# Written-out start and end orders, reordered first loads and four x2 buffers in a two-layer transformer kernel

## What was changed

The common step list now runs only for `s` from 5 to 13. All that comes before and after it is written out call by call, with an order of its own for each engine. The step list itself is ordered anew as well, the stages have other PSUM banks, and `freed` takes one reader and a range of batches.

```diff
-LAG = 6
-STEPS = B + LAG
+FIRST, LAST = 5, 14
...
-        x2 = [sb(f"x2_{i}", [P, D]) for i in range(2)]
+        x2 = [sb(f"x2_{i}", [P, D]) for i in range(4)]
...
-            for s in range(STEPS):
+            for s in range(FIRST, LAST):
                 step(s, s % 2)
...
             sp.dma_start(col[:, :], cols).then_inc(c_in, 16)
             sp.dma_start(x0[0][:, :], x[0]).then_inc(x_in[0], 16)
             sp.dma_start(A0.ctx[0][:, :, :], ctxT[0]).then_inc(A0.ctx_in[0], 16)
+            w_part(2 * KC * D, 3 * KC * D, wv_in)
+            w_part(0, 2 * KC * D, w0_in)
             sp.dma_start(row[:, :], rows.partition_broadcast(P)).then_inc(row_in, 16)
-            sp.dma_start(w_sb[:, 0:2 * KC * D], weights[:, 0:2 * KC * D]).then_inc(w0_in, 16)
-            sp.dma_start(w_sb[:, 2 * KC * D:ATT_W], weights[:, 2 * KC * D:ATT_W]).then_inc(wv_in, 16)
-            sp.dma_start(rhs_raw[:, :, :], rhsT).then_inc(r_in, 16)
+            sp.dma_start(x0[1][:, :], x[1]).then_inc(x_in[1], 16)
+            sp.dma_start(A0.ctx[1][:, :, :], ctxT[1]).then_inc(A0.ctx_in[1], 16)
...
+            load_ctx(0, 0, A1)
+            load_mask(0, 0)
+            load_mask(1, 1)
+            load_w1()
+            load_wo()
+            load_rel()
+            value_blocks(0, 0)
+            load_ctx(2, 0, A0)
+            load_x(2, 0)
+            load_b2()
+            load_experts()
+            value_blocks(1, 1)
+            load_mask(2, 0)
+            load_ctx(3, 1, A0)
+            load_rhs()
...
             run(sp, step)
...
```

On ACT, `gates()` (the tanh of the gates) moves behind the first batch's normalisation. On DVE, `rhs_levels` moves behind the residual of batch 1, and `rhs_taken` behind the shared expert of batch 1. PE's written-out start, and its end, are these in their first and last calls:

```diff
+            norm_t(0, 0, A0.norm)
+            qk(0, 0, A0)
+            vproj(0, 0, A0)
+            scores0(0, 0, 0)
+            scores0(0, 0, 1)
+            scores0(0, 0, 2)
+            scores0(0, 0, 3)
+            pe.wait_ge(A0.t_ready, 1)
+            norm_t(1, 1, A0.norm)
+            qk(1, 1, A0)
+            weights_t0(0, 0, 0)
...
             run(pe, step)
...
+            weighted1(15, 1, 3)
+            pe.wait_ge(A1.pt_done, 61)
+            q_t(14, 0)
+            gathered_t(15, 1)
+            pe.wait_ge(A1.pt_done, 63)
+            q_mm(14, 0)
+            out_t(15, 1, A1)
+            out_proj(15, 1, A1)
+            pe.wait_ge(qt_done, 15)
+            q_t(15, 1)
+            pe.wait_ge(qy_ready, 15)
+            q_mm(15, 1)
```

More of the change, by code:

```diff
@@ L258, in upto, with freed @@
                 eng.wait_ge(s, n)
[L260 to L265, removed]
+        def freed(eng, b, lo, hi, s, d, per=1, k=None):
+            if lo <= b < hi:
+                upto(eng, s, b + d, per, k)
         def at_first(eng, s, b):
@@ new lines, in _ @@
+            rstd(1, 1, A0.norm)
+            add_bo(0, 0)
+            subtract0(0, 0, 0)
+            subtract0(0, 0, 1)
+            rstd(0, 0, FN)
+            subtract0(1, 1, 0)
+            bias_mask(0, 0, 0)
+            rounding(0, 0)
+            softplus(0, 0)
+            activation_root(0, 0)
+            bias_mask(0, 0, 1)
+            add_bo(1, 1)
+            rstd(2, 0, A0.norm)
+            subtract0(1, 1, 1)
+            bias_mask(0, 0, 2)
+            rstd(0, 0, A1.norm)
+            rstd(1, 1, FN)
@@ new lines, in _ @@
+            subtract0(2, 0, 0)
+            rounding(1, 1)
+            subtract0(2, 0, 1)
+            softplus(1, 1)
+            activation_root(1, 1)
+            subtract1(0, 0, 0)
+            add_bo(2, 0)
+            bias_mask(0, 0, 3)
+            subtract1(0, 0, 1)
+            rstd(3, 1, A0.norm)
+            mask_values(1, 1)
+            subtract1(0, 0, 2)
+            bias_mask(1, 1, 0)
+            subtract1(0, 0, 3)
+            bias_mask(1, 1, 1)
+            rstd(1, 1, A1.norm)
@@ new lines, in _ @@
+            bias_mask(1, 1, 2)
+            bias_mask(1, 1, 3)
+            mask_values(2, 0)
+            rstd(2, 0, FN)
+            subtract1(1, 1, 0)
+            rounding(2, 0)
+            softplus(2, 0)
+            activation_root(2, 0)
+            subtract1(1, 1, 1)
+            subtract0(3, 1, 0)
+            subtract1(1, 1, 2)
+            rstd(0, 0, QN)
+            subtract1(1, 1, 3)
+            subtract0(3, 1, 1)
+            rstd(4, 0, A0.norm)
+            bias_mask(2, 0, 0)
+            add_bo(3, 1)
@@ new lines, in _ @@
+            run(pool, step)
+            bias_mask(11, 1, 1)
+            bias_mask(11, 1, 2)
+            bias_mask(11, 1, 3)
+            rstd(11, 1, A1.norm)
+            rstd(12, 0, FN)
+            rstd(14, 0, A0.norm)
+            final(9, 1)
+            rounding(12, 0)
+            softplus(12, 0)
+            add_bo(13, 1)
+            activation_root(12, 0)
+            subtract1(11, 1, 0)
+            rstd(10, 0, QN)
+            subtract1(11, 1, 1)
+            subtract0(13, 1, 0)
+            mask_values(12, 0)
@@ new lines, in _ @@
+            subtract1(11, 1, 2)
+            subtract1(11, 1, 3)
+            subtract0(13, 1, 1)
+            rstd(12, 0, A1.norm)
+            rstd(15, 1, A0.norm)
+            final(10, 0)
+            bias_mask(12, 0, 0)
+            rstd(13, 1, FN)
+            bias_mask(12, 0, 1)
+            bias_mask(12, 0, 2)
+            rounding(13, 1)
+            softplus(13, 1)
+            activation_root(13, 1)
+            bias_mask(12, 0, 3)
+            subtract1(12, 0, 0)
+            subtract0(14, 0, 0)
@@ new lines, in _ @@
+            subtract1(12, 0, 1)
+            subtract0(14, 0, 1)
+            mask_values(13, 1)
+            subtract1(12, 0, 2)
+            rstd(11, 1, QN)
+            subtract1(12, 0, 3)
+            bias_mask(13, 1, 0)
+            rstd(13, 1, A1.norm)
+            bias_mask(13, 1, 1)
+            add_bo(14, 0)
+            bias_mask(13, 1, 2)
+            rstd(14, 0, FN)
+            bias_mask(13, 1, 3)
+            mask_values(14, 0)
+            rounding(14, 0)
+            softplus(14, 0)
@@ new lines, in _ @@
+            activation_root(14, 0)
+            final(11, 1)
+            subtract1(13, 1, 0)
+            subtract1(13, 1, 1)
+            subtract0(15, 1, 0)
+            rstd(12, 0, QN)
+            subtract0(15, 1, 1)
+            subtract1(13, 1, 2)
+            bias_mask(14, 0, 0)
+            subtract1(13, 1, 3)
+            rstd(14, 0, A1.norm)
+            add_bo(15, 1)
+            bias_mask(14, 0, 1)
+            rstd(15, 1, FN)
+            bias_mask(14, 0, 2)
+            bias_mask(14, 0, 3)
@@ new lines, in _ @@
+            rounding(15, 1)
+            mask_values(15, 1)
+            softplus(15, 1)
+            activation_root(15, 1)
+            final(12, 0)
+            subtract1(14, 0, 0)
+            subtract1(14, 0, 1)
+            rstd(13, 1, QN)
+            subtract1(14, 0, 2)
+            subtract1(14, 0, 3)
+            rstd(15, 1, A1.norm)
+            bias_mask(15, 1, 0)
+            bias_mask(15, 1, 1)
+            bias_mask(15, 1, 2)
+            final(13, 1)
+            bias_mask(15, 1, 3)
@@ L518, in _ @@
+            rstd(14, 0, QN)
+            subtract1(15, 1, 0)
+            subtract1(15, 1, 1)
+            subtract1(15, 1, 2)
+            subtract1(15, 1, 3)
+            final(14, 0)
+            rstd(15, 1, QN)
+            final(15, 1)
         @block.scalar
@@ new lines, in _ @@
+            ot_out(0, 0, A0)
+            qk_out0(1, 1)
+            normalise(0, 0, FN)
+            xt_out(0, 0, FN)
+            softplus_exp(0, 0)
+            softplus_log(0, 0)
+            exps0(1, 1, 0)
+            silu_table()
+            silus(0, 0, 0)
+            silus(0, 0, 1)
+            cft_out(0, 0)
+            silus(0, 0, 2)
+            exp_and_log_table()
+            exps0(1, 1, 1)
+            pt_out0(1, 1, 0)
+            normalise(2, 0, A0.norm)
+            pt_out0(1, 1, 1)
@@ new lines, in _ @@
+            xt_out(2, 0, A0.norm)
+            normalise(0, 0, A1.norm)
+            ot_out(1, 1, A0)
+            xt_out(0, 0, A1.norm)
+            qk_out0(2, 0)
+            v_out1(0, 0)
+            normalise(1, 1, FN)
+            qk_out1(0, 0)
+            xt_out(1, 1, FN)
+            softplus_exp(1, 1)
+            softplus_log(1, 1)
+            exps0(2, 0, 0)
+            silu_table()
+            silus(1, 1, 0)
+            pt_out0(2, 0, 0)
+            silus(1, 1, 1)
+            cft_out(1, 1)
@@ new lines, in _ @@
+            silus(1, 1, 2)
+            exp_and_log_table()
+            exps1(0, 0, 0)
+            exps1(0, 0, 1)
+            exps0(2, 0, 1)
+            v_out1(1, 1)
+            pt_out0(2, 0, 1)
+            normalise(3, 1, A0.norm)
+            exps1(0, 0, 2)
+            pt_out1(0, 0, 0)
+            xt_out(3, 1, A0.norm)
+            pt_out1(0, 0, 1)
+            exps1(0, 0, 3)
+            pt_out1(0, 0, 2)
+            ot_out(2, 0, A0)
+            normalise(1, 1, A1.norm)
+            pt_out1(0, 0, 3)
@@ new lines, in _ @@
+            xt_out(1, 1, A1.norm)
+            oc_out(0, 0)
+            qk_out0(3, 1)
+            qk_out1(1, 1)
+            normalise(2, 0, FN)
+            xt_out(2, 0, FN)
+            ot_out(0, 0, A1)
```

(482 more changed lines are left out.)

627 lines of the change are left out of this document (483 added, 144 removed).

## The computation

```python
x = x + tanh(g_xattn[0]) * L0_xattn(layernorm(x), ctx)        # 16 heads, window of 16 keys
x = x + tanh(g_ffn[0])   * L0_ffn(layernorm(x))               # shared expert + top 2 of 8
x = x + tanh(g_xattn[1]) * L1_xattn(layernorm(x), ctx, mask)  # 16 heads, relative bias
x = x + tanh(g_ffn[1])   * L1_ffn(layernorm(x))               # int8-rounded matmul with rhs
```

## Where the time went without the edit

| What | Value |
|---|---|
| Time, median of 3 runs | 472.51 us (472.48 to 473.43) |
| Profiled execution: own time, span | 472.06 us, 470.1 us |
| Instructions in the profile | 13,242 |
| PE busy | 428.2 us, 91% of the span |
| PE weight loads (beside the matmuls) | 381.4 us, 81% |
| DVE / ACT / POOL busy | 294.6 / 345.4 / 319.2 us |
| Mean granted TensorE clock | 0.968 |
| HBM read / written | 12.70 / 2.10 MB |

### Its profile

One profiled execution on the slowest core, in us unless ns is written; L12 is line 12 of the kernel. 1 busy time (PEld: TensorE's weight loads), 2 busy tenths in 40 slices (PEclk: granted clock), 3 DMA queues, 4 the chain that ended last, 5 costly groups with the idle time before them and its releaser, 6 DMA issues.

```text
span 470.1 us, 13242 instructions
## 1 busy us (share of the span) xinstructions
PE 428.2 (91%) x5240; PEld 381.4 (81%) x5240; DVE 294.6 (63%) x798; ACT 345.4 (73%) x817; POOL 319.2 (68%) x517
## 2 busy tenths in 40 slices
PE   1476999999999999999999999999999999999851
PEld 0456889899998998989998989989899999988530
DVE  1234548494957667584949485775758493968552
ACT  5254568787878788697868787887879687777676
POOL 4026468595958687786959586877869595878441
PEclk9867999999999999999999999999999999999986
DMA  7711001010202010111102020101111020100000
GB/s 261 310 29 37 18 22 33 23 31 1 56 1 64 1 41 27 30 35 29 37 3 65 1 64 3 51 15 35 30 30 38 3 63 4 48 13 1 13 0 22
DMA packets 20431, 18.71 MB, mean 40 GB/s; under 512 B 5513, under 2 KB 19474, under 8 KB 19986
## 3 DMA queue, kind: packets, MB, share of 16 engines
q1 hardware_dynamic: 20370, 17.88, 12.4%
HBM read 12.70 MB, written 2.10 MB: 31 GB/s over the span
## 4 chain that ended last, share of the span: by engine, by line
PE 84%; ACT 4%; DVE 3%; DMA 3%; POOL 2%; SPq 1%; issue 1%; ACTq 0%; POOLq 0%; DVEq 0%
PE bank L1134 14%; PE bank L1139 13%; PE bank L990 11%; PE bank L1106 6%; PE bank L1065 6%; PE bank L1000 6%; PE bank L1039 5%; PE bank L1013 4%; PE bank L1055 4%; PE bank L1079 3%; PE bank L1026 3%; DMA x<-in_x_dram 3%; PE bank L1147 2%; PE bank L975 2%; PE bank L1114 2%; PE bank L1097 1%
## 5 line engine op out<-in xcount | busy, mean ns | idle before, releaser
L443 POOL TENSOR_TENSOR bm<-rel_sb,mask_neg 128x512 f32<-128x512 f32 x64 | 81.1, 1289 | 0.0
L1134 PEld LDWEIGHTS bank<-f_xt,w_sb 128*128 128x128 f32 x576 | 68.5, 196 | 6.0 <-issue 5.7
L1134 PE MATMUL bank<-f_xt,w_sb 128*128 128x128 f32 x576 | 72.0, 282 | 0.4 <-DVE a_t L772 0.4
L1139 PE MATMUL bank<-w_sb,h 128*128 128x256 f32 x288 | 67.4, 379 | 0.0
L457 POOL TENSOR_TENSOR a_t<-a_t,a_nm 128x512 f32<-128x512 f32 x64 | 65.3, 1041 | 1.4 <-DVE a_nm L797 1.2
L1139 PEld LDWEIGHTS bank<-w_sb,h 128*128 128x128 f32 x288 | 53.4, 190 | 6.6
L876 DVE SCALAR_TENSOR_TENSOR acc<-bank,cf,acc 128x256 f32<-128x256 f32 x112 | 53.9, 481 | 4.8 <-PE bank L1139 0.7
L650 ACT ACTIVATE h<-bank,col 128x128 f32<-128x128 f32 x144 | 39.7, 354 | 23.0 <-PE bank L1134 23.0
L791 DVE TENSOR_TENSOR a_t<-bank,bm 128x512 f32<-128x512 f32 x64 | 42.4, 684 | 5.0 <-PE bank L1055 4.8
L1000 PE MATMUL bank<-w_sb,a_ctx 128*128 128x256 f32 x128 | 34.9, 396 | 10.4 <-DMA w_sb<-in_weights_dram 10.4
L797 DVE TENSOR_REDUCE a_nm<-a_t 128x4 f32<-128x512 f32 x64 | 41.9, 676 | 0.0
(11 more groups left out here) (136 smaller groups left out, 991.3 us busy)
## 6 DMA issues: line engine op xcount, KB each, us to landing
a_ctx<-in_ctxT_dram SPq DMA_DIRECT2D x32, 128.0 KB, 2.3
a_vb<-a_v SPq DMA_DIRECT2D x96, 25.5 KB, 1.9
w_sb<-in_weights_dram SPq DMA_DIRECT2D x1, 2304.0 KB, 11.6
x<-in_x_dram SPq DMA_DIRECT2D x16, 128.0 KB, 2.2
out_dram<-y SPq DMA_DIRECT2D x16, 128.0 KB, 2.2
w_sb<-in_weights_dram SPq DMA_DIRECT2D x2, 512.0 KB, 6.7
rel_sb<-in_rel_dram SPq DMA_DIRECT2D x1, 1024.0 KB, 12.3
w_sb<-in_weights_dram SPq DMA_DIRECT2D x1, 1024.0 KB, 14.5
```

The lines of the kernel that those rows point to most:

```text
L443: g.tensor_tensor(bm[:, UH * u:UH * (u + 1), :], rel_sb[:, UH * u:UH * (u + 1), :], mask_neg[:, None, :].to_broadcast([P, UH, S]), ALU.add ...
L1134: n = t.matmul(o, wslice(off, k, 0, HID, HID), FN.xt[:, k, :], start=(k == 0), stop=(k == KC - 1))
L1139: return t.matmul(home[:, half_ * D:(half_ + 1) * D], h[par][:, e, :], wslice(2 * ATT_W + W1_W, e, 0, D, D), start=first, stop=True)
```

## A guess before measuring

The prediction took TensorE alone to bound the middle, with idle time only at the ends; 12 (start) + 2.7 (end) + 1.3 (table load) = 16.0 us off 472.5 gave 456.5 us, range 446 to 468.

## Timing with the edit

Run time went up by 2.2%.

The changed kernel takes 483.9 us (median of 4 runs, 481.26 to 484.1) against 472.9 us for the kernel before, a ratio of 1.0219 with a 95% interval of 1.0181 to 1.0257: 2.2% slower.

What follows compares the result with a forecast made beforehand.

Steps and rivals of the forecast that it cites:

- the middle counted as zero: From 100 to 400 us: TensorE busy 300.00 of 300 us at full clock, so no order can gain; no loss summed.
- the strongest way to the other side: Nine remaining middle steps: new banks and list cost PE 2 us each, 18 us, time about 474.5 us; chance of slower 0.10.
- The start: First 60 us, 23.7 us idle: earlier batch 1 and value weights, rhs moved out; 12 us expected back.
- the lowered clock: First 60 us, mean clock 0.86: the 12 us expected back there include some time at a lowered clock.
- The end: From 430 to 455 us: the written-out order closes perhaps half of 5.6 us idle, 2.7 us.
- The table load: Before the final rounding: the last table load of 1.28 us leaves the chain, counted as 1.3 us.

## Looking back

### Why the prediction was wrong

The forecast was 456.5 us, from gains at the start (12 us), at the end (2.7 us) and from a table load (1.3 us), with nothing lost in the middle. The kernel took 483.9 us.

**The main cause.** The change also reorders PE's list for the steps of the middle, and there it puts the first of the four parts of the second attention's scores between two halves of the first attention's. The four parts use four row groups of the array and run together in 1.17 us; the first one alone takes 1.11 us, and the other three another 1.17. That makes each step 0.92 us longer, and TensorE's clock falls to its lower level in four of eight steps, which costs 1.61 us each time. Over these eight steps, from batch 3 to batch 11, this is 13.8 us; the ninth step of the list lost another 0.95 us by the split. In the changed kernel with the second attention's four parts kept together, between the two halves of the first attention's, and nothing else altered, a step took 25.66 us (25.71 in the kernel before), no drop of the clock was left in the middle, and the kernel took 466.88 us. In the kernel before with only that first part moved, the time went from 472.7 to 497.57 us. The new memory banks, the waits and the other engines' orders stayed in the first of these and were absent from the second, so they explain none of the loss in the middle. Why the clock falls in some of the longer steps and not in all stays open.

**The step that failed: the middle counted as zero.** The prediction read 300.00 us busy of 300 and said that an order can only lose there, but then put the loss at zero without a reason, and named 2 us a step, from new banks and the new list, only as the strongest way to the other side. The middle lost 13.8 us in eight steps, 1.73 us a step, which is close to that; it came from the list and not from the banks. The 474.5 us that went with it still held all 16 us of gains, and those failed as well. The diff held what was needed: part `u` reads 32 rows from `32 * u`, and the new list separates part 0 from the rest. The prediction looked at which engine waits, not at how many row groups run at once, and a busy share can't show that.

**The start: right in kind, too large.** The sum took 12 us from the start. TensorE starts at 7.5 us instead of 10.4 (about 8 was forecast), the wait for `rhs` is gone, batch 1's `x` is there at 8.15 us instead of 21.72, and the first batch's router comes 10.4 us sooner, as forecast (some 10). But the lead at the router of batch 3 is 4.8 us. In the kernel with the scores kept whole, which is the same program up to there, it went from 9.3 to 5.7 us, so the term was worth about half, with about 1 us between two executions. Little of the lowered clock came back: its mean over the first 60 us was 0.86 before and 0.89 in the changed kernel, 0.97 in the other. Two parts of what was given back after batch 0 can be sized. The written-out start cuts the second attention's scores of batches 0 and 1 in two each, and each piece costs 1.1 us, 2.2 us in all more than whole ones. And TensorE's eight transposes for `rhs`, 0.9 us, now run behind the first router (at 63 us) instead of ahead of it (at 17 us): that work was put off, not saved. No run undoes these cuts; the rest stays open.

**The end: nothing came.** The sum took 2.7 us from the written-out end. In the kernel with the scores kept whole, the lead over the kernel before is 6.1 us at the router of batch 11, 5.5 at that of batch 15 and 4.4 us at the last residual, so the end lost 1.7 us. Between the last two points TensorE idles 6.7 us instead of 7.6, but its mean granted clock there is 0.91 instead of 0.95 and its busy time 30.24 us instead of 28.24. Why is not shown.

**The table load: 0.45 of 1.3 us.** The load of ScalarE's table had 1.28 us on the chain of waits, but beside it DVE made the scale of the last rounding. Without the load, ScalarE still waits from the end of the normalisation at 474.67 us for that scale and rounds at 475.54, 0.87 us later, where it had been 1.32 (462.49 to 463.81). A term on the chain is worth only its lead over the next chain. The rounding on ScalarE, in the kernel before and in the changed one:

```profile
463.81 0.51 ACT L657 ACTIVATE qf<-q_xn,rsc 128x256 f32<-128x256 f32 x1
```

```profile
475.54 0.51 ACT L860 ACTIVATE qf<-q_xn,rsc 128x256 f32<-128x256 f32 x1 [0.87 <-DVE rsc L1355]
```

So with the second attention's scores kept whole the change is worth 5.8 us (466.88 against 472.68), not 16, and the middle cost more than twice that.

### What to carry to other kernels

Matmuls that use a few rows of the array are to be kept with their siblings on the other row groups: count the groups in flight when an order is changed, for a trace calls TensorE busy with one group (1.11 us for four records) as with four (1.17 us for sixteen). Where an engine is at 100%, compare the instructions in a stretch and its length per unit of work, not the busy share. Before a step list is changed together with other things, time the list by itself: here the place of one part in the list turned a gain of 1.2% into a loss of 2.2%.

### What was not expected of the hardware

TensorE's granted clock fell to 1.2 GHz with the engine at 100% busy in the profile and no wait in the trace: between 60 and 440 us four times in the profiled execution of the changed kernel, seven times in that of the kernel before with the one part moved, and never in those of the three kernels that kept the second attention's scores whole. In the changed kernel each drop set in 2.3 to 2.8 us after the router's add, towards the end of the stretch of attention scores (in the other, 2.3 to 3.3 us), and made its step 1.61 us longer. Not every such step had one: four of the eight from batch 3 to batch 11 did.
